# A first attention in which VectorE's instructions take one stream from SBUF and the other from PSUM

## The edit

The pivot columns (L714, L729) become tensor-scalar instructions with two scalar columns. The second row of a pair of pivots goes to a part of PSUM bank 7, and the identity and the reciprocals of the first attention go to bank 1, so all scores of the first attention use bank 0. The matrix exponential's sums are built in another order: six of them in `expm(0)` on VectorE, none in ScalarE, and one each at the steps 2, 3 and the last.

```diff
+        row2p = ps[0:R, 7, 2 * P:3 * P]
+        eye_pair = ps[:, 1, 0:R]
+        rinv0 = ps[:, 1, R:R + 2 * HEADS].rearrange("p (i h) -> p i h", i=2)
...
+        head_sum = probsT[:].rearrange("p i (m r) -> p (i m) r", r=R)
...
                 def sum_products(t):
...
-                    if t < 2:
+                    if t == 0:
                         pe.wait_ge(v_sb, 2)
                     else:
-                        pe.wait_ge(sub_done, t - 1)
+                        pe.wait_ge(sub_done, t)
                     for d in range(DH):
-                        mm = pe.matmul(ps[:, t % 2, 0:HEADS * HEADS], ident[:, :],
+                        mm = pe.matmul(ps[:, 0, 0:HEADS * HEADS], ident[:, :],
...
-                f = mark(v.scalar_tensor_tensor(out=fcol[:, k:k + 1], in0=X[:, k:k + 1], scalar=RD[:, k:k + 1],
-                                                in1=neg_below[:, k:k + 1], op0=ALU.mult, op1=ALU.mult))
+                f = mark(v.tensor_scalar(fcol[:, k:k + 1], X[:, k:k + 1], RD[:, k:k + 1], neg_below[:, k:k + 1],
+                                         ALU.mult, ALU.mult))
...
-                row = mark(v.scalar_tensor_tensor(out=row2[:, 1:n1], in0=r1[:, 1:n1], scalar=piv[:, 1:2],
+                row = mark(v.scalar_tensor_tensor(out=row2p[:, 1:n1], in0=r1[:, 1:n1], scalar=piv[:, 1:2],
                                                   in1=row2[:, 1:n1], op0=ALU.mult, op1=ALU.add))
...
-                invert(row2[:, 1:2], k + 1)
+                invert(row2p[:, 1:2], k + 1)
...
-                link(v.scalar_tensor_tensor(out=fcol[:, k + 1:k + 2], in0=X[:, k + 1:k + 2], scalar=RD[:, k + 1:k + 2],
-                                            in1=neg_below[:, k + 1:k + 2], op0=ALU.mult, op1=ALU.mult))
+                link(v.tensor_scalar(fcol[:, k + 1:k + 2], X[:, k + 1:k + 2], RD[:, k + 1:k + 2],
+                                     neg_below[:, k + 1:k + 2], ALU.mult, ALU.mult))
                 live = X[:, k + 2:k + 2 + n2]
-                return v.scalar_tensor_tensor(out=live, in0=row2[:, 2:2 + n2], scalar=fcol[:, k + 1:k + 2], in1=live,
+                return v.scalar_tensor_tensor(out=live, in0=row2p[:, 2:2 + n2], scalar=fcol[:, k + 1:k + 2], in1=live,
                                               op0=ALU.mult, op1=ALU.add)
...
-            def add_eye(buf, c):
-
-                return v.scalar_tensor_tensor(out=buf, in0=eye_pair[:].unsqueeze(1).to_broadcast([P, PAIRS, R]), scalar=c,
+            def with_eye(dst, buf, c):
+
+                return v.scalar_tensor_tensor(out=dst, in0=eye_pair.unsqueeze(1).to_broadcast([P, PAIRS, R]), scalar=c,
                                               in1=buf, op0=ALU.mult, op1=ALU.add)
 
             def expm(e):
 
-                if e == 1:
-                    v.wait_ge(ex_pol, 1)
-                    link(v.scalar_tensor_tensor(out=pol, in0=A, scalar=cf[7], in1=pol, op0=ALU.mult, op1=ALU.add))
-                    add_eye(pol, cf[6]).then_inc(ex_dve, 1)
+                if e == 0:
+                    with_eye(pol, A, cf[6] / cf[7])
+                    with_eye(EF[:, 0], A, cf[3] / cf[4])
+                    link(with_eye(head_sum, A, 1.0))
+                    v.wait_ge(ex_ps, 1)
+                    v.scalar_tensor_tensor(out=halves(pol), in0=halves(pol), scalar=cf[7] / cf[8], in1=pair_banks(EX0),
+                                           op0=ALU.mult, op1=ALU.subtract)
+                    v.scalar_tensor_tensor(out=halves(EF[:, 0]), in0=halves(EF[:, 0]), scalar=cf[4] / cf[5], in1=pair_banks(EX0),
+                                           op0=ALU.mult, op1=ALU.subtract)
+                    v.scalar_tensor_tensor(out=halves(head_sum), in0=pair_banks(EX0), scalar=-cf[2], in1=halves(head_sum),
+                                           op0=ALU.mult, op1=ALU.add).then_inc(ex_dve, 1)
                 elif e == 2:
-                    v.wait_ge(ex_pol, 2)
-                    link(v.scalar_tensor_tensor(out=EF[:, 0], in0=A, scalar=cf[4], in1=EF[:, 0], op0=ALU.mult, op1=ALU.add))
-                    link(add_eye(EF[:, 0], cf[3]))
+                    v.wait_ge(ex_dve, 1)
                     v.wait_ge(ex_ps, 3)
...
-                    link(v.reciprocal(rinv[:, t % 2, :], rowmax[:, t % 2, :]))
+                    link(v.reciprocal(rinv0[:, t % 2, :], rowmax[:, t % 2, :]))
...
-                    v.tensor_tensor(dst, dst, rinv[:, t % 2, :].unsqueeze(2).to_broadcast([P, HEADS, DH]),
+                    v.tensor_tensor(dst, dst, rinv0[:, t % 2, :].unsqueeze(2).to_broadcast([P, HEADS, DH]),
                                     ALU.mult).then_inc(heads_out, 1)
...
-                    a.mul(halves(pol), pair_banks(EX0), -cf[8]).then_inc(ex_pol, 1)
-                    a.mul(halves(EF[:, 0]), pair_banks(EX0), -cf[5]).then_inc(ex_pol, 1)
```

More of the change, by code:

```diff
@@ L133, in fused_blocks @@
         sgn = sb("sgn", [P, R])
-        eye_pair = sgn
+        row2p = ps[0:R, 7, 2 * P:3 * P]
+        eye_pair = ps[:, 1, 0:R]
+        rinv0 = ps[:, 1, R:R + 2 * HEADS].rearrange("p (i h) -> p i h", i=2)
         EG = sb("EG", [P, 2, PAIRS, R])
@@ L176, in fused_blocks @@
         diag_ready, isd_ready = sem("diag_ready"), sem("isd_ready")
-        a_ready, ex_ps, ex_act, ex_dve, ex_pol = (sem(s) for s in ("a_ready", "ex_ps", "ex_act", "ex_dve", "ex_pol"))
+        a_ready, ex_ps, ex_act, ex_dve = (sem(s) for s in ("a_ready", "ex_ps", "ex_act", "ex_dve"))
         stats_ready, rstd_ready, xn_ready = sem("stats_ready"), sem("rstd_ready"), sem("xn_ready")
@@ L813, in expm @@
                 elif e == 2:
-                    v.wait_ge(ex_pol, 2)
-                    link(v.scalar_tensor_tensor(out=EF[:, 0], in0=A, scalar=cf[4], in1=EF[:, 0], op0=ALU.mult, op1=ALU.add))
-                    link(add_eye(EF[:, 0], cf[3]))
+                    v.wait_ge(ex_dve, 1)
                     v.wait_ge(ex_ps, 3)
-                    v.scalar_tensor_tensor(out=halves(pol), in0=pair_banks(EX0), scalar=-1.0, in1=halves(EF[:, 0]),
+                    v.scalar_tensor_tensor(out=halves(pol), in0=pair_banks(EX0), scalar=-cf[8] / cf[5], in1=halves(EF[:, 0]),
@@ L819, in expm @@
                                            op0=ALU.mult, op1=ALU.add).then_inc(ex_dve, 1)
                 elif e == 3:
-                    v.wait_ge(ex_dve, 2)
-                    link(v.scalar_tensor_tensor(out=EF[:, 0], in0=A2, scalar=cf[2], in1=A, op0=ALU.mult, op1=ALU.add))
-                    link(add_eye(EF[:, 0], 1.0))
                     v.wait_ge(ex_ps, 4)
-                    v.scalar_tensor_tensor(out=halves(EF[:, 0]), in0=pair_banks(EX1), scalar=-1.0, in1=halves(EF[:, 0]),
+                    v.scalar_tensor_tensor(out=halves(EF[:, 0]), in0=pair_banks(EX1), scalar=-cf[5], in1=halves(head_sum),
@@ L829, in expm @@
                     v.wait_ge(ex_act, 3 + SQUARINGS)
-                    add_eye(A3[:], -1.0).then_inc(ex_dve, 1)
+                    with_eye(A3[:], A3[:], -1.0).then_inc(ex_dve, 1)
             def ln_stats(i, h):
@@ L955, in shift_scores @@
                     v.wait_ge(s_ps, T * n + t + 1)
-                    s = by_head(ps[:, t % 2, :])
+                    s = by_head(ps[:, t % 2 if n else 0, :])
                     v.tensor_reduce(rowmax[:, t % 2, :], s, AX.X, ALU.max).then_inc(max_done, 1)
```

## What the kernel has to compute

```python
# block 0: attention over the 16 heads of one token, DH = 9
attn = softmax(einsum('nthd,ntkd->nthk', q * DH ** -0.5, k))
out = einsum('nthk,ntkd->nthd', attn, v)
...
# the rotation: exp of one antisymmetric 64x64 matrix per sequence
A[:, iu, ju] = v; A[:, ju, iu] = -v
R = expm(A)
# P (144x64) enters through an orthonormal basis, for which the kernel
# eliminates two 64x64 matrices (W, then M)
```

## Where the time went without the edit

| what | value |
|---|---|
| time, median of 3 | 547.97 us (547.4 to 549.12) |
| the profiled execution's own time, and its span | 553.56 us, 551.2 us |
| busy: TensorE, VectorE, ScalarE, GpSimd | 399.3, 358.3, 128.6, 165.8 us |
| mean granted TensorE clock | 0.796 |
| the chain that ended last | TensorE 47%, VectorE 40%, issue 5% |
| the pivot column's first use on M (L714), 32 times | 14.9 us, 467 ns each |
| the weighting of the heads (L992), 8 times | 6.9 us, 858 ns each |

### Its profile

One profiled execution on the slowest core, in us unless ns is written; L12 is line 12 of the kernel. 1 busy time (PEld: TensorE's weight loads), 2 busy tenths in 40 slices (PEclk: granted clock), 3 DMA queues, 4 the chain that ended last, 5 costly groups with the idle time before them and its releaser, 6 DMA issues.

```text
span 551.2 us, 8503 instructions
## 1 busy us (share of the span) xinstructions
PE 399.3 (72%) x3201; PEld 265.9 (48%) x3201; DVE 358.3 (65%) x1134; ACT 128.6 (23%) x222; POOL 165.8 (30%) x167
## 2 busy tenths in 40 slices
PE   4599966527263695465799978497688948887797
PEld 3355745416152574454345854255434724355437
DVE  6642458999999898984646785867655162576311
ACT  1021123000010110111242004676221203673230
POOL 3101684370826453510102324501300212142102
PEclk9995677657585886776799659659999958899599
DMA  9932200001010001010000020000000000000001
GB/s 217 198 86 69 49 0 2 7 5 12 1 12 2 10 7 13 7 16 8 0 0 1 2 80 1 0 1 3 1 1 2 1 0 0 1 4 1 1 0 43
DMA packets 26951, 11.88 MB, mean 22 GB/s; under 512 B 22120, under 2 KB 25696, under 8 KB 26832
## 3 DMA queue, kind: packets, MB, share of 16 engines
q1 hardware_dynamic: 25788, 6.44, 6.0%
q10 hardware_dynamic: 1124, 4.91, 4.0%
HBM read 9.64 MB, written 1.70 MB: 21 GB/s over the span
## 4 chain that ended last, share of the span: by engine, by line
PE 47%; DVE 40%; issue 5%; ACT 4%; DMA 2%; POOL 2%; SPq 0%; DVEq 0%; POOLq 0%; ACTq 0%
PE ps L273 10%; PE ps L274 8%; DVE fcol L714 7%; DVE fcol L729 6%; PE ps L663 6%; PE ps L286 4%; PE ps L523 4%; PE ps L432 3%; DVE kexp L990 3%; PE ps L351 3%; PE ps L552 2%; DVE xn L854 2%; DVE rowmax L957 1%; PE ps L539 1%; PE ps L362 1%
## 5 line engine op out<-in xcount | busy, mean ns | idle before, releaser
L1303 POOL TENSOR_TENSOR x<-x,delta 128x144 f32<-128x144 f32 x48 | 23.6, 495 | 127.3 <-DVE delta L1014 66.7
L286 PE MATMUL ps<-W,ident 64*64 64x66 f32 x128 | 17.9, 276 | 54.1 <-DVE W L732 53.7
L286 PEld LDWEIGHTS ps<-W,ident 64*64 64x64 f32 x128 | 12.9, 172 | 65.9 <-DVE W L732 60.0
L273 PE MATMUL ps<-xmT,w 128*128 128x512 f32 (+1 forms) x60 | 35.4, 674 | 8.3 <-DVE xmT L869 8.3
L1328 POOL TENSOR_TENSOR kexp<-probs,qkv 128x2304 f32<-128x2304 f32 x4 | 24.4, 6100 | 47.2 <-ACT probs L1222 47.2
L663 PE MATMUL ps<-w,hT 128*128 128x144 f32 (+1 forms) x240 | 38.4, 324 | 0.0
L1366 POOL COPY vexp<-qkv 32x144 f32<-32x144 f32 x64 | 24.0, 375 | 43.2 <-ACT qkv L1173 39.5
L663 PEld LDWEIGHTS ps<-w,hT 128*128 128x128 f32 (+1 forms) x240 | 35.6, 219 | 1.6 <-issue 1.2
L1222 ACT ACTIVATE probs<-probs 128x512 f32<-128x512 f32 (+1 forms) x24 | 13.5, 561 | 96.2 <-DVE probs L961 86.2
L1328 POOL TENSOR_TENSOR hT<-probs,qkv 128x2304 f32<-128x2304 f32 x4 | 24.4, 6097 | 35.5 <-ACT probs L1222 35.5
L432 PE MATMUL ps<-ident,xn 128*72 128x128 f32 x96 | 18.7, 360 | 21.1 <-DVE xn L854 17.4
(11 more groups left out here) (174 smaller groups left out, 932.8 us busy)
## 6 DMA issues: line engine op xcount, KB each, us to landing
kexp<-rot_w_dram ACTq DMA_DIRECT2D x1, 2560.0 KB, 19.9
hT<-ada_w_dram SPq DMA_DIRECT2D x3, 540.0 KB, 5.1
w<-fc_w_dram ACTq DMA_DIRECT2D x4, 360.0 KB, 23.5
w<-fc_w_dram SPq DMA_DIRECT2D x2, 360.0 KB, 4.8
x<-x_in_dram SPq DMA_DIRECT2D x1, 576.0 KB, 6.4
o_scratch<-kexp SPq DMA_DIRECT2D x32, 18.0 KB
o<-o_scratch SPq DMA_DIRECT2D x8, 72.0 KB, 1.9
out_dram<-x SPq DMA_DIRECT2D x2, 288.0 KB, 2.4
```

The costliest lines, as they stand in the source:

```text
L273: pe.matmul(dst, lhs(0, k0), rhs(0, k0), start=True, stop=False)
L286: mm = pe.matmul(ps[0:R, 7, ROW2 * i:ROW2 * i + stop - k], ident[0:R, k + i:k + i + 1].to_broadcast([R, R]), src[:, k:stop], start=True, s ...
L1303: g.tensor_tensor(x[:, t, :], x[:, t, :], delta[:, t % 4, :], ALU.add).then_inc(done, 1)
```

## A guess before measuring

The prediction took VectorE to set the pace in the first attention, its two-SBUF-input instructions standing still until GpSimd's instruction ends. From 548 us it took 58 off and gave 11 back: 501 us, range 488 to 516.

## Timing with the edit

The edit saved 7.6% of the run time.

The changed kernel takes 508.54 us (median of 4 runs, 503.17 to 510.72), the kernel before 547.68 us beside it: a ratio of 0.924 with a 95% interval of 0.920 to 0.928. So the two profiles lie 50 us apart and the timed medians 39 us.

What follows compares the result with a forecast made beforehand.

Steps and rivals of the forecast that it cites:

- nearly all of the gain on the columns' form: First attention, VectorE: pivot columns with one streamed SBUF input and scalar columns save 46 us on W, 8 us on M.
- 58 us off VectorE: First attention: 46 us from columns on W, 8 from the first use on M, about 4 from head weighting.
- a term that was mis-sized: First attention, pivot columns: each new-form instruction counted at 0.22 us, so 63 x 0.22 = 13.9 us stay on W.
- 11 us back: First attention: part of the 58 us lost again to TensorE queueing, the single score bank and bunched matrix sums.
- elimination steps that queue behind a TensorE close to full: Between 60 and 240 us: TensorE's 107 us busy would nearly fill 122 us, delaying elimination; main part of 11 us.
- the single bank for the scores: First attention: keeping all scores in one PSUM bank costs a little, within the 11 us.
- the bunched matrix sums: Six instead of two matrix sums of 1.2 us at one stage cost a little, within the 11 us.
- one short tensor-scalar instruction: Tensor-scalar of 0.13 us, SBUF to SBUF, inside GpSimd's 0.94 us add: taken to show the new form passes.
- its strongest way to a slower kernel: Scalar columns from SBUF count as a second stream, waits stay, bunched sums add: about 553 us; slower, chance 0.03.

## Looking back

### Why the prediction was right

**The cause.** The time of 508.54 us lies 7.5 us above the forecast of 501 and within its 488 to 516. The change took 39 us off (547.68 to 508.54 us) because VectorE no longer stands still behind GpSimd. In the kernel before, an instruction of VectorE with two tensor inputs in SBUF that met one of GpSimd's products of 5.3 to 6.1 us lasted until that product was over: twelve pivot columns of 64x1 elements took 4.4 to 5.25 us instead of 0.2, and all 126 of them 82.0 us, against 32.8 us after the change. With the columns alone put back into the old form the kernel took 551.48 us, against 549.65 us for the one before, a ratio of 0.999. With VectorE left alone and GpSimd's products cut into parts, the columns' waits got as short as the parts, 1.70 us at most, and the kernel took 535.38 instead of 549.65 us. The Trainium skill (SBUF — State Buffer, Who interferes with whom) says that a VectorE instruction with two SBUF inputs contends with a GpSimd instruction that reads SBUF, and that the port pair the two share is an exclusive lock, where the order of issue decides who blocks. The traces agree: a column issued 1.7 us into a product of 6.09 us took 4.43 us and ended with it.

**That the whole set had to change, and not the columns alone.** The prediction put nearly all of the gain on the columns' form. The sum came out, but the attribution was incomplete. In the new form alone, with the second row still in SBUF, the columns did fall to 0.26 us, yet the kernel took 537.74 us against 549.65, a gain of 12 us instead of 39: the update of W from that row, next in line with two inputs in SBUF, rose from 8.6 to 36.7 us. A wait of this kind goes to the next instruction that can have it. So, by the ratios, the columns alone bring 2.3% of the time (1.7 to 2.8%), the rest of the change alone nothing (0.999 times), and both together 7.6%.

**The size of what is removed.** The prediction took 58 us off VectorE. On the pivot columns the traces show 49.2 us (82.0 to 32.8) and on the weighting of the heads 4.5 us (6.9 to 2.4), together 53.7 us. The difference is a term that was mis-sized: the new form of the column was counted at 0.22 us as the old one unhindered, but measured 0.256 to 0.265 us.

**What comes back.** The prediction gave 11 us back: to elimination steps that queue behind a TensorE close to full, and a little to the single bank for the scores and the bunched matrix sums. This step failed. In the attention, 141.6 us long now, TensorE was busy for 99.7 us, at a mean granted clock that had risen from 0.70 to 0.81, and VectorE's idle time grew by 1.5 us only; the nine matrix sums took VectorE 11.0 us before and after. The chain of waits through the attention does hold more of TensorE, 50.2 us instead of 34.3, but it holds 51.7 us too with the columns alone put back into the old form, where the kernel took as long as before: that share doesn't come from the shorter columns. What the single bank costs by itself in the changed kernel, no run shows. What came back was something else: the product of A with its signs and the product of the reciprocals with the identity, both still with two inputs in SBUF, now met GpSimd's products and lasted 5.0 and 4.0 us instead of 1.2 and 0.2, which is 7.6 us. Freeing these two as well shortened the attention by 1.7 us only, as a copy then stood 4.83 us behind GpSimd.

So the sum came close in part by luck: forecast were 58 - 11 = 47 us, and measured on these instructions 53.7 - 7.6 = 46.1 us, two errors, of 4.3 and 3.4 us, that nearly cancel. The attention is 48.0 us shorter between the two profiles.

**The form with scalar columns.** The prediction inferred from one short tensor-scalar instruction inside a GpSimd add that the new form would pass; the contrary, at 553 us, was its strongest way to a slower kernel, to which it gave a chance of 3%. It passed: 126 times, 0.254 us at the least and at the most 0.27 us under GpSimd's products.

**What stays open.** VectorE's busy time fell by 46.9 us (358.3 to 311.4), and the profiled executions lie 50.4 us apart, but the timed medians only 39 us. About 3 us of this belong to the one execution of before that was profiled: after its attention it took 293.1 us at a mean granted clock of 0.84, while the changed kernel and the one with the columns put back took 290.1 and 290.3 us there at 0.87 to 0.88. Repeated runs of the changed kernel differ by more than those of the one before, with mean granted TensorE clocks of 0.857 at 503.17 us, 0.835 at 507.59 us and 0.838 at 509.50 us. In which stretch the longer ones lose their time isn't in a trace, and no run tried it.

### What to carry to other kernels

A tiny instruction with a mean of near a microsecond can be a wait in disguise: look at its single occurrences beside the other engines in the timeline, and see what ends when it ends. Where VectorE and GpSimd work side by side, go through all of VectorE's instructions in that stretch and not only the long ones, because a wait taken from one is inherited by the next that reads two tensors from SBUF. If the inputs can't be moved to PSUM or made scalar columns, cutting GpSimd's instruction into parts bounds each wait of an instruction with two tensors in SBUF (1.7 us instead of 5 on a column here), but more instructions then wait, and a copy from SBUF to SBUF stood through all three parts (5.12 us).

### What the runs showed of the hardware

An instruction with a single input can stand behind GpSimd too: the copy of M, 64x64 from SBUF to SBUF, took 4.83 us when issued 0.6 us into a product of 5.35 us, and 0.19 us in the kernel before and in the changed one. With the product cut into three parts it took 5.12 us, to the end of the third, where the pivot columns and updates got in after one. Reductions, reciprocals, the 64x1 tensor-scalar instructions and all instructions with one tensor in PSUM passed under the same products (the tensor-scalar of 64x144 from PSUM in 0.36 us). The Trainium skill (VectorE: DVE Perf Modes, What auto-detection actually checks) has a mode that uses both SBUF ports for a single source, if source and destination are in SBUF and their outermost dimensions of more than one element are both even or equal; the copy's stand agrees with it, and so do two copies of the same size from SBUF to PSUM, which passed under a product of 5.38 us in 0.46 us together; no run tells the mode from another reason.

Scalar columns in SBUF do not count as a second stream here: the pivot column reads three operands from SBUF and passes. Its form costs 0.256 to 0.265 us where the old one, unhindered, took about 0.20 to 0.21.
